# Pre-LN attention and quantised FFN block: x loaded in exchanged layout, its LayerNorm applied by GpSimd from broadcast statistics

**Profile.** One profiled execution on the slowest core, in us unless ns is written; L12 is line 12 of the kernel. 1 busy time (PEld: TensorE's weight loads), 2 busy tenths in 40 slices (PEclk: granted clock), 3 DMA queues, 4 the chain that ended last, 5 costly groups with the idle time before them and its releaser, 6 DMA issues.

```text
span 1631.3 us, 45281 instructions
## 1 busy us (share of the span) xinstructions
PE 1598.3 (98%) x16514; PEld 1259.9 (77%) x16514; DVE 1230.2 (75%) x3717; ACT 1153.8 (71%) x3069; POOL 456.1 (28%) x607
## 2 busy tenths in 40 slices
PE   8999999999999999999999999999999999998699
PEld 7778888787788888777787888787777888776354
DVE  6787777777777877777777777777687777677587
ACT  5676776767676776767777676767677676766487
POOL 5132322313232232323323231323323232333100
PEclk9999999999999999999999999999999999999799
DMA  5100101010100101010010101001010101000498
GB/s 175 40 27 23 45 27 49 19 53 27 53 15 28 53 25 44 28 53 15 28 52 28 43 25 53 28 16 52 27 53 17 52 27 53 15 27 28 147 387 318
DMA packets 47961, 92.83 MB, mean 57 GB/s; under 512 B 3840, under 2 KB 3840, under 8 KB 47744
## 3 DMA queue, kind: packets, MB, share of 16 engines
q1 hardware_dynamic: 47744, 89.93, 16.1%
HBM read 56.37 MB, written 33.55 MB: 55 GB/s over the span
## 4 chain that ended last, share of the span: by engine, by line
PE 95%; DVE 1%; ACT 1%; issue 1%; POOL 0%; POOLq 0%; DVEq 0%; ACTq 0%
PE bank L1114 21%; PE bank L1020 15%; PE bank L1022 14%; PE bank L1021 14%; PE bank L1099 11%; PE bank L1133 10%; PE bank L1223 3%; PE bank L1118 2%; PE bank L1041 2%; PE bank L1220 1%; PE bank L1213 1%; ACT queries_hi L599 0%; ACT kq L601 0%; DVE probs_t L843 0%; DVE probs L857 0%
## 5 line engine op out<-in xcount | busy, mean ns | idle before, releaser
L648 ACT ACTIVATE probs<-probs,neg_max 128x384 f32<-128x384 f32 (+1 forms) x1024 | 610.0, 599 | 10.2 <-DVE neg_max L857 8.1
L857 DVE CUSTOM_DVE_ANT_0 probs<-bank,mask 128x384 f32<-128x384 f32 (+1 forms) x1024 | 508.8, 534 | 49.1 <-PE bank L1099 38.9
L1114 PE MATMUL bank<-ident,probs 128*128 128x128 f32 x2944 | 421.2, 278 | 6.7 <-ACT probs_t L641 3.5
L1114 PEld LDWEIGHTS bank<-ident,probs 128*128 128x128 f32 x2944 | 331.8, 141 | 98.2 <-issue 52.9
L641 ACT COPY probs_t<-bank 128x384 f32<-128x384 f32 (+1 forms) x512 | 238.2, 465 | 231.7 <-PE bank L1114 221.0
L843 DVE COPY probs_t<-bank 128x384 f32<-128x384 f32 (+2 forms) x512 | 311.8, 609 | 72.4 <-PE bank L1118 70.5
L544 POOL COPY spread<-inv_sum 128x128 f32<-128x128 f32 x256 | 74.4, 291 | 942.1 <-DVE inv_sum L847 604.2
L648 ACT ACTIVATION_READ_ACCUMULATOR probs<-probs,neg_max 128x1 f32 x1024 | 194.4, 190 | 0.0
L1133 PE MATMUL bank<-probs_t,v 128*32 128x128 f32 x5888 | 175.9, 275 | 0.8 <-ACT probs_t L641 0.8
L1133 PEld LDWEIGHTS bank<-probs_t,v 128*32 128x32 f32 x5888 | 158.4, 111 | 23.6 <-issue 22.4
L865 DVE TENSOR_TENSOR att<-bank,probs_t 128x512 f32<-128x512 f32 x64 | 44.2, 691 | 157.0 <-PE bank L1133 155.2
(11 more groups left out here) (128 smaller groups left out, 2883.3 us busy)
## 6 DMA issues: line engine op xcount, KB each, us to landing
x_res<-in_L_attn_x_dram SPq DMA_DIRECT2D x64, 256.0 KB, 2.7
out_dram<-x_res SPq DMA_DIRECT2D x64, 256.0 KB, 2.0
out_dram<-v SPq DMA_DIRECT2D x32, 512.0 KB, 6.7
x_in<-in_L_attn_x_dram SPq DMA_DIRECT2D x15, 1024.0 KB, 5.3
probs<-out_dram SPq DMA_DIRECT2D x12, 512.0 KB, 6.5
probs_t<-out_dram SPq DMA_DIRECT2D x12, 512.0 KB, 6.6
x_in<-out_dram SPq DMA_DIRECT2D x8, 512.0 KB, 6.5
x_in<-in_L_attn_x_dram SPq DMA_DIRECT2D x4, 256.0 KB, 3.5
```

What stands on the lines that cost most here:

```text
L648: nc.scalar.activation(probs[:, j, cols], probs[:, j, cols], ACT.Exp, bias=neg_max[:, j:j + 1], scale=-1.0, accum_out=row_sum[:, j:j + 1]) ...
L857: nc.vector.tensor_tensor_reduce(out=probs[:, j, cols], in0=scores[h][:, cols], in1=mask[:, cols], scale=-SCALE, scalar=FAR, op0=ALU.add, ...
L1114: last = nc.tensor.transpose(t_bank[h % 2][:, j * P:(j + 1) * P], probs[:, parity * HG + h, j * P:(j + 1) * P], ident[:, :])
```

**Timings so far.**

| | before |
|---|---|
| median of three runs | 1633.2 us (1632.44 to 1633.46) |
| profiled execution, time / span | 1633.08 us / 1631.3 us |
| busy: TensorE / VectorE / ScalarE / GpSimd | 98% / 75% / 71% / 28% |
| chain that ended last, TensorE's share | 95% |
| DMA, mean over the span | 57 GB/s |

**Computes.**

```python
def _layernorm(x, axis=-1, eps=1e-05):
    m = jnp.mean(x, axis=axis, keepdims=True)
    v = jnp.var(x, axis=axis, keepdims=True)
    return (x - m) / jnp.sqrt(v + eps)

def attn(x, wq, bq, wk, bk, wv, bv, wo, bo):      # 16 heads of 32, |i - j| <= 128
    q, k, v = (heads(x @ w.T + b) for w, b in ((wq, bq), (wk, bk), (wv, bv)))
    scores = einsum('bhqd,bhkd->bhqk', q, k) * dh ** -0.5 + sliding_window_bias
    out = einsum('bhqk,bhkd->bhqd', softmax(scores), v)
    return merge(out) @ wo.T + bo

def ffn(x, weight, bias):                         # ternary weight, 8-bit input
    w_scale = mean(abs(weight))
    q_weight = sign(weight) * (abs(weight) > 0.5 * w_scale)
    i_scale = max(abs(x)) / 127.0
    q_input = clip(round(x / i_scale), -128.0, 127.0)
    return einsum('bsk,ok->bso', q_input, q_weight) * w_scale * i_scale + bias

x = x + attn(_layernorm(x), ...)
x = x + ffn(_layernorm(x), ...)
```

**Change tried.** The host also hands in x with its two dimensions exchanged (x_cols). The kernel loads a chunk of it into x_t, so that channels lie on partitions, and the rows one block at a time into x_row, from which VectorE takes the statistics. Once a chunk TensorE transposes the 8 columns of mean and rstd into o_bank; ScalarE copies them to SBUF; a DMA writes them as rows into a part of the output in DRAM that is written later, and a second DMA reads them back onto all partitions. GpSimd subtracts the mean and multiplies by rstd in x_t, ScalarE takes xt_hi from x_t, and GpSimd xt_lo. The first chunk still goes the old way. The splits move from slots 3 to 6 to slots 4 to 7; some small tiles now share memory.

```diff
         9: ["K1"], 10: ["O"], 11: ["K2"], 12: ["K3"], 13: ["Q0"], 14: ["O"], 15: ["Q1"]}
-X_SLOT = 3
+X_SLOT = 4
+LOAD_SLOT, ROW_SLOT, STAT_SLOT = 8, 4, 10
+X_CENTRE = {14: [0, 1], 15: [2, 3]}
+X_SCALE = {15: [0], 0: [1], 2: [2, 3]}
+X_CENTRE_FIRST, X_SCALE_FIRST = {2: [0, 1, 2, 3]}, {3: [0, 1, 2, 3]}
...
         x_in = sb("x_in", [P, CB, D], F32)
+        x_row = sb("x_row", [P, D], F32)
         x_res = sb("x_res", [P, 2, D], F32)
...
         ln_stat = sb("ln_stat", [P, CB, 2], F32)
-        ln_rstd = sb("ln_rstd", [P, CB], F32)
         minus_half = sb("minus_half", [P, CB], F32)
...
         pick_b = sb("pick_b", [P, P], BF16)
-        bias_rows = sb("bias_rows", [P, D], BF16)
+        bias_rows = x_row[:, D // 2:D].bitcast(BF16)
         x1_stat = sb("x1_stat", [P, 2, CB, 4], F32)
...
         rstd1 = sb("rstd1", [P, BLOCKS + 1], F32)
-        q_scale = sb("q_scale", [P, BLOCKS + 1], F32)
+        q_scale = x_row[:, 0:BLOCKS + 1]
         peak = sb("peak", [P, 2, BLOCKS + 1], F32)
-        y_offset = sb("y_offset", [P, BLOCKS + 1], F32)
+        y_offset = x_row[:, P:P + BLOCKS + 1]
...
         wf_stage = x_in
+        x_t = x_in
+        stat_flat = ternary[:, :, :].rearrange("p t n -> p (t n)").bitcast(F32)
+        stat_rows = stat_flat.rearrange("p (i k r) -> p k i r", i=CB, k=2)
...
+        def stats_turned(c, s):
+            if c == 0 and s == 0:
+                return 1
+            return c + 2 if s == STAT_SLOT and c + 2 < CHUNKS else None
         def by_vector(b):
...
             def load_x(c):
-                sp.dma_start(x_in[:, :, :], x_blocks[:, bass.ds(c * CB, CB), :]).then_inc(x_loaded, 16)
+                sp.dma_start(x_t[:, :, :], x_turned[:, :, c * CHUNK:(c + 1) * CHUNK]).then_inc(x_loaded, 16)
+            def load_row(c, i):
+                sp.wait_ge(bn_done, c * CB + i)
+                sp.dma_start(x_row[:, :], x_blocks[:, c * CB + i, :]).then_inc(row_loaded, 16)
+            def turn_stats(c):
+                sp.wait_ge(stat_copied, c)
+                flat = out_rows[c * CHUNK:c * CHUNK + 2, :].rearrange("a d -> (a d)")
+                sp.dma_start(flat.rearrange("(j p) -> j p", p=P), x_row[0:2 * CB, 0:P]).then_inc(stat_out, 16)
+                sp.wait_ge(stat_out, 16 * c)
+                sp.wait_ge(x_normed, (c - 1) * KT)
+                sp.dma_start(stat_flat[:, :], flat.partition_broadcast(P)).then_inc(stat_wide, 16)
...
             sp.wait_ge(unit_done, HEAD_X_DONE)
+            load_row(1, 0)
             load_x(1)
+            load_row(1, 1)
             load_weight("o")
+            load_row(1, 2)
             sp.dma_start(bias_v[:, :], bv.partition_broadcast(P)).then_inc(bv_loaded, 16)
...
             sp.dma_start(bias_o[:, :], bo.partition_broadcast(P)).then_inc(bo_loaded, 16)
+            load_row(1, 3)
+            turn_stats(1)
...
                 for s, kind, i, u in us:
-                    if x_in_slot(s, last) == CB - 1:
-                        sp.wait_ge(x_turned, (c + 1) * CB)
+                    if ROW_SLOT <= s < ROW_SLOT + CB and c + 2 < CHUNKS:
+                        load_row(c + 2, s - ROW_SLOT)
+                    if s == STAT_SLOT and c + 2 < CHUNKS:
+                        turn_stats(c + 2)
+                    if s == LOAD_SLOT and not last:
+                        sp.wait_ge(x_free, (c + 1) * CB)
                         if isinstance(c, int) and c + 2 >= CHUNKS:
...
+            def x_centre(k, t):
+                if t == 0:
+                    pool.wait_ge(stat_wide, 16 * k)
+                    pool.wait_ge(x_loaded, 16 * (k + 1))
+                part = x_t[:, t, :].rearrange("p (i r) -> p i r", r=P)
+                nc.gpsimd.tensor_tensor(part, part, stat_rows[:, 0, :, :], ALU.subtract).then_inc(x_centred, 1)
+            def x_scale(k, t):
+                pool.wait_ge(x_centred, (k - 1) * KT + t + 1)
+                part = x_t[:, t, :].rearrange("p (i r) -> p i r", r=P)
+                nc.gpsimd.tensor_tensor(part, part, stat_rows[:, 1, :, :], ALU.mult).then_inc(x_normed, 1)
+            def x_rest(c, i):
+                cols = slice(i * P, (i + 1) * P)
+                pool.wait_ge(x_high, c * CB + i + 1)
+                nc.gpsimd.tensor_tensor(xt_lo[:, :, cols], x_t[:, :, cols], xt_hi[:, :, cols].bitcast(F32),
+                                        ALU.subtract).then_inc(x_free, 1)
+            def x_work(c, s, first):
+                centre, scale = (X_CENTRE_FIRST, X_SCALE_FIRST) if first and s < X_SLOT else (X_CENTRE, X_SCALE)
+                k = c + 1 if s < X_SLOT else c + 2
+                if k >= CHUNKS:
+                    return
+                for t in centre.get(s, ()):
+                    x_centre(k, t)
+                for t in scale.get(s, ()):
+                    x_scale(k, t)
             def step(c, half, first, last, phase):
...
                     q = s // GROUPS
-                    if s == 12 and not (isinstance(c, int) and c + 2 >= CHUNKS):
+                    if s == 9 and not (isinstance(c, int) and c + 2 >= CHUNKS):
                         rstd(c + 2)
...
                         kq_rest(done[0], done[1], 1 - half, kq_before(c, s - 1))
+                    if x_in_slot(s, last) is not None:
+                        x_rest(c, x_in_slot(s, last))
                     if s % GROUPS == 1 and not (first and q == 0):
...
                             residual(c * CB - 1 + q, (q + 1) % 2)
+                    x_work(c, s, first)
                     if last and s == 3:
...
-            def x_split(c, i):
-                act.wait_ge(x_turned, c * CB + i + 1)
-                nc.scalar.copy(xt_hi[:, :, i * P:(i + 1) * P], o_bank[:, :].rearrange("p (t r) -> p t r", t=KT)
-                               ).then_inc(x_high, 1)
+            def x_split(c, i, u_before):
+                act.wait_ge(x_normed, (c + 1) * KT)
+                act.wait_ge(unit_done, u_before + 1)
+                nc.scalar.copy(xt_hi[:, :, i * P:(i + 1) * P], x_t[:, :, i * P:(i + 1) * P]).then_inc(x_high, 1)
...
                                      accum_out=small[:, 0:1]).then_inc(w_sums, 1)
+            def keep_stats(k):
+                act.wait_ge(stat_turned, k)
+                nc.scalar.copy(x_row[0:2 * CB, 0:P], o_bank[0:2 * CB, 0:P]).then_inc(stat_copied, 1)
...
                     if x_in_slot(s, last) is not None:
-                        x_split(c, x_in_slot(s, last))
+                        x_split(c, x_in_slot(s, last), unit_in(c, first, last, s - 1)[2])
                     exponential(n, parity, 1, keys)
...
                         copy_even(n - 1, 1 - parity, 2, keys_before)
+                    if stats_turned(c, s):
+                        keep_stats(stats_turned(c, s))
                     exponential(n, parity, 2, keys)
...
-                nc.vector.bn_stats(bn[:, i % 2, :], x_in[:, i, :]).then_inc(bn_done, 1)
+                if k > 0:
+                    dve.wait_ge(row_loaded, 16 * ((k - 1) * CB + i + 1))
+                    dve.wait_ge(stat_out, 16 * (k - 1))
+                nc.vector.bn_stats(bn[:, i % 2, :], x_row[:, :] if k > 0 else x_in[:, i, :]).then_inc(bn_done, 1)
                 dve.wait_ge(bn_done, k * CB + i + 1)
...
-                nc.vector.tensor_scalar(x_in[:, i, :], x_in[:, i, :], ln_stat[:, i, 0:1], ln_rstd[:, i:i + 1],
+                nc.vector.tensor_scalar(x_in[:, i, :], x_in[:, i, :], ln_stat[:, i, 0:1], ln_stat[:, i, 1:2],
                                         ALU.subtract, ALU.mult).then_inc(normed, 1)
...
                 head_low(u)
-            dve.wait_ge(x_loaded, 2 * 16)
-            for j in range(CB // 2):
+            for j in range(CB):
                 block_stats(j, 1)
-            head_low(HEAD_KQ[2])
-            for j in range(CB // 2, CB):
-                block_stats(j, 1)
-            head_low(HEAD_KQ[3])
-            head_low(HEAD_KQ[4])
-            dve.wait_ge(rstd_done, 3)
-            norm(0, 1)
-            norm(1, 1)
-            head_low(HEAD_KQ[5])
+                head_low(HEAD_KQ[2 + j])
             dve.wait_ge(consts, N_CONST)
...
                     maximum(n, parity, 3, keys)
-                    if x_in_slot(s, last) is not None:
-                        dve.wait_ge(x_high, c * CB + x_in_slot(s, last) + 1)
-                        x_rest(x_in_slot(s, last), o_bank, x_free)
                     if has_previous:
...
                         x1_stats((s - 1) // GROUPS, half, c * CB - 1 + (s - 1) // GROUPS, done[2])
-                    if first and s in (0, 1):
-                        norm(s + 2, 1)
                     no_more = isinstance(c, int) and c + 2 >= CHUNKS
-                    if 8 <= s < 12 and not no_more:
-                        if s == 8:
-                            dve.wait_ge(x_loaded, 16 * 3 + 16 * c if isinstance(c, int) else c * 16 + 48)
-                        block_stats(s - 8, c + 2)
-                    if s >= 12 and not no_more:
-                        if s == 12:
```

(34 more changed lines are left out.)

**Effect.** Change in run time: -0.71%.

| | before | after |
|---|---|---|
| median of the runs | 1632.8 us | 1621.3 us (1621.1 to 1622.7) |
| ratio, 95% interval | | 0.9929 [0.9917, 0.9942] |
| span of the profiled execution | 1631.3 us | 1619.4 us |

The kernel became faster by 11.5 us; 24.3 us had been forecast. The time lies inside the range, but the gain is less than half of what the sum said.

The account below looks back on a forecast made before the run. TensorE was taken to bound the kernel where the change acts. The sum was 1633.2 - 36.0 (transposes of x) + 2.3 (transposes of statistics) + 3 (row loads) + 6 (GpSimd in chunk 0) = 1608.5 us, range 1598 to 1624.

Parts of the forecast that it names:

- The direction and the bound: Whole kernel: faster by over 0.2%, chance 0.90; TensorE, busy 87.00 of 87.00 us in steady chunks, sets the time.
- GpSimd has room for the new work: Steady chunks: twelve more GpSimd operations at about 1.30 us; fullest slots hold some 4.2 us, under the 5.4 us available.
- the price of the transposes: Chunks 1 to 15: removing 240 TensorE transposes of x at 0.15 us each saves 36.0 us.
- the start: Chunk 1's rows loaded one by one delay the last head unit, 3 us; eight GpSimd operations in chunk 0 add 6 us.
- the transposes of the statistics: TensorE queue: 15 added transposes of mean and rstd at about 0.15 us each cost 2.3 us.
- The step that failed: VectorE has slack and loses the normalisation and the rest of the split, so it does not set the end; no cost.
- The eight GpSimd operations in slots 2 and 3: Chunk 0: 10.4 us of GpSimd work holds up spread and the split, costing 6 us with some of it hidden.
- The way to slower: GpSimd at 2.3 us an operation makes spread late 3 us in 14 chunks, about 1650 us; slower had chance 0.06.

**Why the prediction was only half right.**

The direction and the bound were right: TensorE sets the time of the steady chunks, work taken out of its queue shortens them, and GpSimd has room for the new work. The forecast was a gain of 24.3 us, the measured one is 11.5 us. **The main cause of the small gain is a new wait that the forecast did not have: in slot 8 (of the 16 slots of a chunk of four blocks) of 14 chunks TensorE starts K's first products 0.89 us late, because VectorE is late to empty the bank (of V's last piece, V4) that they need, 12.5 us in all. It takes back half of the 25.7 us that the missing transposes gave.** With the row statistics moved out of slot 7 and nothing else changed, slot 8 went back from 5.96 to 5.07 us and the kernel took 1611.4 us.

That the time still lies inside the stated range is partly luck. The wait (12.5 us) and the price of the transposes (10.3 us) made the forecast too fast; the start, the transposes of the statistics, slot 12 and the end, all cheaper than forecast, gave back 9.8 us.

1. **The step that failed: VectorE has slack, loses work, and so does not set the end.** The first two parts are right: VectorE was busy 75% of the span before and 72% after. But what made TensorE wait was not the load, it was what stood in VectorE's queue ahead of one hand-over. In slot 7 VectorE already had 1.3 us of x1 statistics (of the rows after attention, for the second LayerNorm); the change moved the row statistics of x from slots 8 to 11 to slots 5 to 8, and so put 0.9 us more right in front of the addition that frees the bank for K0, K's first piece. That hand-over had about 0.05 us to spare before, so almost all of the 0.9 us became a wait. The forecast looked for new waits at GpSimd only.

2. **The price of the transposes was mis-sized.** The forecast divided the busy time of the 240 transposes of x by their number, 0.15 us each, 36.0 us. The slots from which they went became shorter by 1.71 us a chunk, 25.7 us over 15 chunks, 0.11 us each. With 240 such transposes put back, and no reader, the kernel took 1647.5 us, 26.2 us more, of which 1.5 us is a lower clock near the end, while their busy time still read 0.15 us each. So nothing but the transposes themselves was saved, no wait for their readers. In the trace they overlap with their neighbours: four show 0.60 us busy, but the product behind starts 0.35 us after them, and 0.43 us later than without them. The Trainium skill says in "Perfetto Trace Analysis", section "Identifying the Most-Contended Engine", that matmul busy time is not a good measure of how near TensorE is to its limit, because pipelined instructions look smaller in the trace. This trace agrees that busy time misleads, but here it made the transposes look larger (0.15 against 0.11 us). What an instruction costs is read from when its successor starts with it and without it, or from the length of a slot with and without it.

3. **The start was overrated: 9 us forecast, some 5 us measured.** The chain of row loads is real: each row was loaded only after the statistics of the one before, and the first score came 2.1 us later, at 34.85 us. Slot 0 then took 5.46 us instead of 3.50; 1.6 us of that was the half clock (1.2 of 2.4 GHz) that TensorE had after standing 3.72 us, the rest mainly a wait of 0.29 us before the transpose of the statistics. With the four rows loaded at once TensorE stood 1.56 us, the first score came at 33.43 us, slot 0 took 3.51 us and the clock stayed full. The eight GpSimd operations in slots 2 and 3, thought to cost 6 us, ran their 10.1 us almost wholly beside TensorE's work: by the lengths of the slots, spread (the repeated inverse row sums) came late by 0.2 us in slot 3 and 0.6 us in slot 4, 0.8 us in all.

4. **The transposes of the statistics cost nearly nothing.** The forecast put 0.15 us down for each, 2.3 us in all; in slot 10 the next instruction starts 0.04 us after them, and slot 10 is no longer than before.

5. **The way to slower did not come about.** It had GpSimd slow down to 2.3 us an operation beside a busy VectorE, a figure that no run shows. GpSimd's operations take 1292 to 1305 ns with 42% of the span busy, and took 1303 with 28% before; in the steady chunks TensorE's waits name no GpSimd line. The slots are also longer than the forecast assumed: it took a stretch of 87 us for one chunk, but chunks of the kernel before take 91 to 95 us, so 5.9 us a slot on average. GpSimd had more room than the forecast gave it.

The pieces add up: -25.7 (transposes) + 12.5 (K0's wait in chunks 0 to 13) + 2.1 (first score) + 2.7 (rest of chunk 0: slot 0 +2.0, spread +0.8) - 0.8 (slot 12, where GpSimd's rstd used to hold up spread) - 2.5 (chunk 15 and tail) = -11.7 us; the spans differ by 11.9 us. Of the last piece 1.7 us is the half clock, which the kernel before had for 3.4 us in chunk 15 and the changed one had not. No run shows that the change brought this: the kernel with the transposes put back and the one with the row statistics moved had the half clock in chunk 15 too, after having it at the start like the changed one. The cause of the remaining 0.8 us stays open.

**What to carry to other kernels.**

Price an instruction of a pipelined engine by how much later its successor starts than without it, not by its busy time; here that was 0.11 us instead of 0.15. When work moves to other slots of an engine with slack, look at what stands right behind it in that engine's queue: if that is a hand-over that the bounding engine is about to need, the new work costs whatever it exceeds the time to spare there by. Here 0.9 us of work cost 0.89 us in each of 14 chunks, with VectorE busy 72% of the span. Moving it one slot, to where no such hand-over follows, gave all of it back.

**What the runs showed of the hardware.**

The granted clock of TensorE moved between kernels that differ little. Before the first score the changed kernel stood 3.72 us; then it had half the clock (1.2 of 2.4 GHz) for 3.4 us, mean 0.89 over the 15 us from 31 to 46 us. The kernel with the transposes put back stood 3.79 us, with the same mean of 0.89; the kernel with the statistics moved stood 3.50 us, with a mean of 0.77. After 1.56 us in the kernel with the rows loaded at once, and after 1.67 us in the kernel before, it stayed at 1.00. The Trainium skill, in "TensorE: Matmul & The Clock Gate", section "Part 1: The HAM clock gate", says that the gate follows how busy TensorE has been; the start of these kernels agrees, at half the clock around the three long waits and at full clock after the two short ones.

The length of the last wait does not tell all. In chunk 15 all five kernels stand for 1.55 us at the same place; four of them have 3.4 us at half the clock soon after it (mean 0.94 over the 30 us from 1470 us in two of them), and only the changed one keeps 1.00 there. What decides between them no run here shows. Such a stretch costs 1.5 to 1.7 us, as much as a small change brings, so the clock rows of two profiles are compared before a difference of that size is explained. It shows from run to run too: seven runs of the kernel before took 1630.9 to 1636.3 us, at a mean clock from 0.994 in the fastest to 0.991 in the slowest.

The way over DRAM for 4 KB of statistics was free here: the reading back onto 128 partitions (512 KB) landed in 4.2 us (median), inside the four slots that the kernel leaves for it, and GpSimd's first subtraction of a chunk never waited for it.
